# Row maxima from bf16 copies of keys and queries, two heads as a pair

### Which function is being tuned?

```python
q = (hidden_states @ Wq).reshape(b, s, H, DK)      # b = 8, s = 512, H = 16, DK = 64
k = (hidden_states @ Wk).reshape(b, s, H, DK)
v = (hidden_states @ Wv).reshape(b, s, H, DK)
bias = jnp.transpose(rel_bias[buckets], (2, 0, 1))[None]
scores = jnp.einsum('bqhd,bkhd->bhqk', q, k) * SM_SCALE + bias
attn = jax.nn.softmax(scores, axis=-1)
out = jnp.einsum('bhqk,bkhd->bqhd', attn, v).reshape(b, s, H * DK)
return out @ Wo
```

### What was edited?

ScalarE makes bf16 copies of the high parts of keys and queries of both heads (`rounded_pair`, two instructions a slot). The row maxima's scores are computed from them: the matmul of head 0 contracts over partitions 0 to 63, that of head 1 over 64 to 127, and each of the four query tiles is done for both heads, one after the other, into the two banks. The wait for a free bank is now for both banks, ahead of head 0. In the slot the eight stand as (0, 1), (2, 3), (4, 5), (6, 7), and the weighted values of the second and third group follow each other directly. To make room, the logarithm of the sums shares `inv_sum`, and the residual input shares `x_in`. The scores wait for the placed high and low operands themselves, which the row maxima no longer read.

```diff
+        k_bf = sb("k_bf", [P, 2, S], BF16)
+        q_bf = sb("q_bf", [P, 2, S], BF16)
-        log_sum = sb("log_sum", [P, S])
-        x_res = sb("x_res", [P, NT, D])
...
                 def load_residual(b):
-                    sp.wait_ge(x1_ready, at(b, 1, 0))
-                    sp.dma_start(x_res[:, :, :], ...
+                    if b + 1 < B:
+                        sp.wait_ge(xn_ready, at(b + 1, 1, 1))
+                    else:
+                        sp.wait_ge(x1_ready, at(b - 1, 1, 1))
+                    sp.dma_start(x_in[:, :, :], ...
...
+                def rounded_pair(b, p):
+
+                    act.wait_ge(mx_mm, at(b, 8 * NP, 8 * (p - 1)))
+                    act.wait_ge(q_hi_ready, at(b, NP, p + 1))
+                    nc.scalar.activation(k_bf[:, p % 2, :], raw(k_hi[:, :]), ACT.Copy).then_inc(bf_ready, 1)
+                    nc.scalar.activation(q_bf[:, p % 2, :], raw(q_hi[:, :]), ACT.Copy).then_inc(bf_ready, 1)
...
-                    act.wait_ge(inv_ready, at(b, NP, p))
-                    nc.scalar.activation(log_sum[:, :], sums[:, :], ACT.Ln, scale=-1.0).then_inc(log_ready, 1)
+                    act.wait_ge(inv_refined, at(b, NP, p))
+                    nc.scalar.activation(inv_sum[:, :], sums[:, :], ACT.Ln, scale=-1.0).then_inc(log_ready, 1)
...
                     exponentials(b, p, 3)
                     if project:
                         high_queries(b, p + 2)
+                        rounded_pair(b, p + 2)
...
                 def row_maxima(b, p, tiles):
 
                     for i in tiles:
-                        h, t = i // NT, i % NT
+                        h, t = i % 2, i // 2
...
                 def maxima_scores(b, p, tiles):
 
                     for i in tiles:
-                        h, t = i // NT, i % NT
+                        h, t = i % 2, i // 2
                         if i == 0:
-                            pe.wait_ge(a0_placed, at(b, 64 * NP, 64 * (p + 1)))
+                            pe.wait_ge(bf_ready, at(b, 2 * NP, 2 * (p + 1)))
                             pe.wait_ge(m_placed, at(b, H, 2 * p))
-                        if i == 1 and p == 2:
-                            pe.wait_ge(v_copied, at(b, 2 * NT, 2 * NT))
-                        if i == NT:
-                            pe.wait_ge(a1_placed, at(b, 64 * NP, 64 * (p + 1)))
-                        if i >= 2:
-                            pe.wait_ge(mx_found, at(b, 8 * NP, 8 * p + i - 1))
-                        nc.tensor.matmul(MX[:, i % 2, :], qa[:, p % 2, h, t * P:(t + 1) * P],
-                                         kab[:, p % 2, h, 0, :], start=True, stop=True).then_inc(mx_mm, 1)
+                            if p == 2:
+                                pe.wait_ge(v_copied, at(b, 2 * NT, 2 * NT))
+                        elif h == 0:
+                            pe.wait_ge(mx_found, at(b, 8 * NP, 8 * p + i))
+                        nc.tensor.matmul(MX[:, h, :], q_bf[rows(h), p % 2, t * P:(t + 1) * P],
+                                         k_bf[rows(h), p % 2, :], start=True, stop=True).then_inc(mx_mm, 1)
...
                     scores_b(b, p, 2)
-                    if ahead:
-                        maxima_scores(b, p + 1, (2,))
                     if outputs:
                         denominators(b, p - 1, project)
                     if ahead:
-                        maxima_scores(b, p + 1, (3,))
+                        maxima_scores(b, p + 1, (2, 3))
...
                     if outputs:
                         weighted_values(b, p - 1, 1)
-                    if ahead:
-                        maxima_scores(b, p + 1, (6,))
                     if outputs:
                         weighted_values(b, p - 1, 2)
                     if ahead:
-                        maxima_scores(b, p + 1, (7,))
+                        maxima_scores(b, p + 1, (6, 7))
```

More of the change, by code:

```diff
@@ L218, in attention @@
         flip_bf = inv_sum.bitcast(BF16)[:, 0:P]
-        stats1 = log_sum[:, 0:6 * B * NT].rearrange("p (t s) -> p t s", s=6)
+        stats1 = sums[:, 0:6 * B * NT].rearrange("p (t s) -> p t s", s=6)
         lines_bf = x_out[0:H].rearrange("p t d -> p (t d)").bitcast(BF16)[:, 0:N1]
@@ L271, in attention @@
         b_placed = stream_sem("b_placed", 64 * NP)
+        bf_ready = stream_sem("bf_ready", 2 * NP)
         mx_mm = stream_sem("mx_mm", 8 * NP)
@@ L522, in load_x @@
                     sp.wait_ge(xn_ready, at(b, 1, 0))
+                    if b >= 2:
+                        sp.wait_ge(x1_ready, at(b - 2, 1, 1))
                     sp.dma_start(x_in[:, :, :], x[bass.ds(b, 1)].rearrange("o (t p) d -> p (o t) d", p=P)
@@ L526, in load_residual @@
                 def load_residual(b):
-                    sp.wait_ge(x1_ready, at(b, 1, 0))
-                    sp.dma_start(x_res[:, :, :], x[bass.ds(b, 1)].rearrange("o (t p) d -> p (o t) d", p=P)
+                    if b + 1 < B:
+                        sp.wait_ge(xn_ready, at(b + 1, 1, 1))
+                    else:
+                        sp.wait_ge(x1_ready, at(b - 1, 1, 1))
+                    sp.dma_start(x_in[:, :, :], x[bass.ds(b, 1)].rearrange("o (t p) d -> p (o t) d", p=P)
                                  ).then_inc(xr_landed, 16)
@@ L537, in slot @@
                     place_pair(b, p + 2)
-                load_residual(0)
                 place_pair(0, 0)
@@ L551, in _ @@
                             store_x1(b)
[L552 to L558, removed]
+                            if b + 2 < B:
+                                load_x(b + 2)
+                            else:
+                                load_residual(B - 1)
+                        elif (nb, p) == (0, 4):
+                            load_residual(b)
                 for p in LAST:
@@ L563, in _ @@
                 sp.wait_ge(x1_stored, at(B, 16, 0))
-                sp.wait_ge(x_landed, at(B, 16, 16))
+                sp.wait_ge(x_landed, at(B - 1, 16, 16))
             @block.gpsimd
@@ L738, in log_sums @@
                     act.wait_ge(sums_copied, at(b, NP, p + 1))
-                    act.wait_ge(inv_ready, at(b, NP, p))
-                    nc.scalar.activation(log_sum[:, :], sums[:, :], ACT.Ln, scale=-1.0).then_inc(log_ready, 1)
+                    act.wait_ge(inv_refined, at(b, NP, p))
+                    nc.scalar.activation(inv_sum[:, :], sums[:, :], ACT.Ln, scale=-1.0).then_inc(log_ready, 1)
                 def inverse_sums(b, p):
                     act.wait_ge(log_ready, at(b, NP, p + 1))
-                    act.wait_ge(inv_refined, at(b, NP, p))
-                    nc.scalar.activation(inv_sum[:, :], log_sum[:, :], ACT.Exp, scale=-1.0).then_inc(inv_ready, 1)
+                    nc.scalar.activation(inv_sum[:, :], inv_sum[:, :], ACT.Exp, scale=-1.0).then_inc(inv_ready, 1)
                 def copy_max_row(b, p, h):
@@ L813, in _ @@
                 high_queries(0, 0)
+                rounded_pair(0, 0)
                 for n in range(2 * H):
@@ L821, in _ @@
                 high_queries(0, 1)
+                rounded_pair(0, 1)
                 for p in FIRST:
@@ L928, in residual @@
                     dve.wait_ge(xr_landed, at(b, 16, 16))
-                    nc.vector.tensor_tensor(x_out[:, :, :], x_out[:, :, :], x_res[:, :, :],
+                    nc.vector.tensor_tensor(x_out[:, :, :], x_out[:, :, :], x_in[:, :, :],
                                             ALU.add).then_inc(x1_ready, 1)
@@ L1169, in scores_a @@
                     pe.wait_ge(p_ready, at(b, 4 * NP, 4 * p + u - 1))
+                    if u == 0:
+                        pe.wait_ge(a0_placed, at(b, 64 * NP, 64 * (p + 1)))
+                    if u == 2:
+                        pe.wait_ge(a1_placed, at(b, 64 * NP, 64 * (p + 1)))
                     for kt in (kt0, kt0 + 1):
```

### What does the profiler show before the change?

One profiled execution on the slowest core, in us unless ns is written; L12 is line 12 of the kernel. 1 busy time (PEld: TensorE's weight loads), 2 busy tenths in 40 slices (PEclk: granted clock), 3 DMA queues, 4 the chain that ended last, 5 costly groups with the idle time before them and its releaser, 6 DMA issues. The chain is left out here.

```text
span 1336.4 us, 19896 instructions
## 1 busy us (share of the span) xinstructions
PE 1206.5 (90%) x5619; PEld 708.9 (53%) x5619; DVE 954.7 (71%) x2466; ACT 663.0 (50%) x1081; POOL 748.3 (56%) x596
## 2 busy tenths in 40 slices
PE   4779999999999999999999999999999982599991
PEld 1354446444644464455445544654464432489991
DVE  5567885888588858876886788587858755356665
ACT  3536555555455546554556455555545542244440
POOL 1025663756576756675757666675657664334441
PEclk9689999999999999999999999999999996789996
DMA  7744452644364545554454444454536415422226
GB/s 202 229 101 103 103 129 65 150 108 109 81 148 97 115 93 122 115 131 93 113 115 113 113 109 99 107 127 97 120 84 149 99 28 187 121 60 64 65 62 199
DMA packets 112385, 151.23 MB, mean 113 GB/s; under 512 B 16668, under 2 KB 56492, under 8 KB 112200
## 3 DMA queue, kind: packets, MB, share of 16 engines
q1 hardware_dynamic: 107960, 141.04, 44.3%
q0 software_dynamic: 4320, 8.92, 2.0%
HBM read 35.12 MB, written 15.08 MB: 38 GB/s over the span
## 5 line engine op out<-in xcount | busy, mean ns | idle before, releaser
L583 POOL TENSOR_TENSOR half_sum<-probs 128x1024 f32<-128x1024 f32 x128 | 304.3, 2378 | 243.5 <-ACT probs L728 229.4
L886 DVE CUSTOM_DVE_ANT_0 ps<-ps,bias_qk 128x512 f32<-128x512 f32 x512 | 349.4, 705 | 69.5 <-PE ps L1126 59.9
L728 ACT ACTIVATE probs<-ps 128x1024 f32<-128x1024 f32 x256 | 256.6, 1022 | 83.5 <-DVE ps L897 79.3
L1200 PE MATMUL ps<-probs,v_sb 128*64 128x512 f32 x1024 | 279.6, 627 | 3.9 <-DVE o_sb L913 3.9
L897 DVE TENSOR_TENSOR ps<-ps,bias_kq 128x218 f32<-128x218 f32 (+1 forms) x512 | 197.0, 437 | 113.1 <-PE ps L1183 110.8
L1126 PE MATMUL ps<-kab,qa 128*128 128x512 f32 x512 | 211.5, 452 | 15.0 <-DVE row_max L886 14.5
L1126 PEld LDWEIGHTS ps<-kab,qa 128*128 128x128 f32 x512 | 91.5, 188 | 233.3 <-DVE row_max L886 131.2
L588 POOL TENSOR_TENSOR key_sum<-half_sum 128x512 f32<-128x512 f32 x128 | 183.3, 1432 | 55.1 <-PE ps L1220 46.2
L1171 PE MATMUL ps<-qa,kab 128*128 128x512 f32 x512 | 160.2, 414 | 2.8 <-ACT probs L728 2.8
L1183 PE MATMUL ps<-qb,kab 128*128 128x512 f32 x512 | 152.7, 400 | 0.0
L1502 POOL DMA_INDIRECT y_dram<-y_sb,rows x71 | 68.0, 958 | 100.2 <-ACT y_sb L1543 100.2
(11 more groups left out here) (212 smaller groups left out, 1826.0 us busy)
## 6 DMA issues: line engine op xcount, KB each, us to landing
kab<-k_hi SPq DMA_DIRECT2D x128, 256.0 KB
qa<-q_hi SPq DMA_DIRECT2D x256, 128.0 KB
kab<-k_lo SPq DMA_DIRECT2D x128, 128.0 KB
qb<-q_lo SPq DMA_DIRECT2D x128, 128.0 KB
rows<-rows_dram SPq DMA_DIRECT2D x71, 65.0 KB
y_in<-y_dram SPq DMA_DIRECT2D x8, 512.0 KB, 4.8
bias_qk<-line_bf_dram SPq DMA_DIRECT2D x1, 3584.0 KB, 14.2
w_raw<-w SPq DMA_DIRECT2D x8, 352.0 KB, 6.1
```

The costliest lines, as they stand in the source:

```text
L583: nc.gpsimd.tensor_tensor(half_sum[:, :], pr[:, 0:2, :].rearrange("p t s -> p (t s)"), pr[:, 2:4, :].rearrange("p t s -> p (t s)"), ALU.ad ...
L728: nc.scalar.activation(probs[:, p % 2, h, kt:kt + 2, :], ST[:, kt:kt + 2, :], ACT.Exp).then_inc(p_ready, 1)
L886: nc.vector.tensor_tensor_reduce(out=MX[:, i % 2, :], in0=MX[:, i % 2, :], in1=bias_qk[:, (2 * p + h) % H, off:off + S], scale=1.0, scalar ...
L1200: ins = nc.tensor.matmul(PV[rows(h), :], v_sb[:, kt, n * DK:(n + 1) * DK], probs[:, p % 2, h, kt, :], start=kt == 0, stop=kt == NT - 1)
```

### How long did it take before?

| what | value |
|---|---|
| time, median of 3 (lowest to highest) | 1341.3 us (1340.34 to 1341.36) |
| the profiled execution's own time, and its span | 1338.19 us, 1336.4 us |
| mean granted TensorE clock | 0.956 |
| busy share of the span: PE, DVE, ACT, POOL | 90%, 71%, 50%, 56% |
| row maxima's matmuls (L1126), 512 of them | 211.5 us busy, 452 ns each |
| row maxima on VectorE (L886), 512 of them | 349.4 us busy, 705 ns each, and 72.4 us for the readout |
| exponentials (L728), 256 of them | 256.6 us busy, 1022 ns each |

### What was predicted before the run?

TensorE was taken to bound the attention. Pairs save 1.1 us a slot; after copy delays, reduction waits and routing slots, about 0.6 us in 60 slots, 36 us, remains: 1305 us, range 1283 to 1332 us.

### Did it help?

New time over old: 1.0050, so close to no change.

| what | before | after |
|---|---|---|
| time, median of 7 | 1340.34 us | 1347.31 us (1344.53 to 1348.79) |
| ratio to before, 95% interval | | 1.0050 (1.0039 to 1.0062) |
| the profiled execution's own time, and its span | 1338.19 us, 1336.4 us | 1348.79 us, 1347.0 us |
| mean granted TensorE clock | 0.956 | 0.938 |
| busy share of the span: PE, DVE, ACT, POOL | 90%, 71%, 50%, 56% | 87%, 72%, 55%, 55% |

What follows compares the result with a forecast made beforehand.

Steps and rivals of the forecast that it cites:

- TensorE bounds the attention, so its saving comes off the slot: Attention slots: TensorE, busy 252.75 of 260 us, sets the time; its saving mostly shortens the slot until VectorE's chain takes over.
- A pair costs 0.35 to 0.43 us, 1.1 us less in a slot: Row-maxima matmuls: two heads side by side cost about one single; four pairs take 1.5 to 1.7 us, before 2.6 to 2.8.
- The bf16 copies delay the maxima by 0.2 to 0.3 us a slot: ScalarE: two added instructions of about 0.6 us ahead of the maxima's copies delay each slot by 0.2 to 0.3 us.
- TensorE must see both reductions done before the next pair: Row maxima: TensorE waits for two VectorE reductions, 2 x 0.705 us, before the next pair; counted against the saving, not priced separately.
- The shared buffers cost nothing: Residual and logarithm buffers: sharing should cost nothing, as their loads and reads lie a slot or more apart.
- The slots with routing, one or two in eight, gain little: Slots with routing work, one or two in eight: VectorE sets their length, so they gain little.
- 0.6 us was counted in 60 slots of 64: Whole attention: after the delays about 0.6 us is saved in each of 60 slots, 36 us in all.
- The strongest way to the other side: Pairs don't overlap, saving only 0.5 us a slot against 0.7 us costs: near 1354 us; slower by over 0.2%, chance 0.10.

### Why was the prediction wrong?

**The measured outcome** is 7 us slower (1347.31 us against 1340.34, ratio 1.0050), where 1305 us was forecast. The main cause is a hold of VectorE by GpSimd in one slot of eight, the one in which VectorE chooses the experts of the sequence before. In the changed kernel VectorE reaches two tiny routing instructions 0.16 us later against GpSimd, and they fall behind two long GpSimd instructions instead of one. They took 0.17 and 1.25 us before and 1.25 and 2.32 us after. TensorE waited 4.06 us instead of 1.83, its clock was half for the following 4 us and more in all seven sequences (before, in four of seven), and the slot grew from 18.3 to 21.1 us, seven times (0.6 us of it is a longer wait at its head, told next). With GpSimd made to start after them they took 0.17 and 0.22 us, and the changed kernel took 1309.66 us instead of 1347.31; the kernel before gained only 12.5 us by the same wait. The difference, 25 us, is what the change lost there.

**TensorE bounds the attention, so its saving comes off the slot: right in three slots of eight.** They shortened by 0.55 to 0.7 us. In the slots with extra work at their head the end of VectorE's list decides. There the low part of the queries, which the transposes need, stood behind a refinement that GpSimd's half sum held to 1.57 us, and TensorE waited 1.16 us instead of 0.55. With the two exchanged on VectorE in the slots ahead of these, the changed kernel gained 22.8 us and the old one 8.1: another 15 us that the change had lost. In the first slot of a sequence, which gained nothing either, TensorE waits 0.5 us at its end for the same low part, and not at all before; no run tried to take that wait away.

**A pair costs 0.35 to 0.43 us, 1.1 us less in a slot: right for the pairs, but not for their neighbours.** A pair costs 0.32 us start to start between other groups, and the eight matmuls of an ordinary slot went from 2.56 to 1.35 us. The matmuls beside them became slower, which the sum didn't hold: two of the scores take 0.56 or 0.57 us where they took 0.46, and a matmul of the projections at either side of a pair 0.33 or 0.34 where it took 0.23 or 0.24. That is 0.45 us a slot; 0.15 us came back as two groups of weighted values now follow each other. So an ordinary slot saves 0.8 us, 13.56 us against 12.78, once the bf16 copies are out of the way. The Trainium skill, "TensorEngine Tiling (Array Packing)", section "Key Properties", says that different tiles can execute in parallel and that a change of tiling mode drains the engine. The trace agrees: the two heads share 0.39 us, and the first full-height matmul behind a pair starts its successor after 0.34 us, where in the kernel before the same matmul behind a full-height one took 0.24 us.

**The bf16 copies delay the maxima by 0.2 to 0.3 us a slot: right in two slots of eight.** Moved behind the copies of the maxima in five slots of eight, they gave back 0.23 us in two of them, next to nothing in the other three, and 4 to 5 us in all.

**TensorE must see both reductions done before the next pair: a term for nothing.** With each matmul waiting for its own bank alone the kernel took 1346.91 us, with the same slots.

**The shared buffers cost nothing: not contradicted.** Between 240 and 1020 us no wait of the changed kernel is put down to the shared residual input or to its loads, and ScalarE's logarithm isn't seen to wait for its buffer; no run separates the shared buffers.

**The slots with routing, one or two in eight, gain little: this is the step that failed.** They were put down as VectorE's and priced at zero, as if VectorE's durations were fixed; one of them lost 2.84 us in seven sequences. The rest of the step is off as well: 0.6 us was counted in 60 slots of 64, though one or two in eight would have left 48 to 56, and only the 24 slots of three kinds gained about that. The old trace had the sign: a comparison of 64 numbers a row that took 1.25 us and ended with the GpSimd instruction beside it. There a shift of 0.16 us made the two instructions 2.15 us longer. The strongest way to the other side was sought in pairs that don't overlap, which the trace refutes.

**The size was about right without the holds, in part by luck.** About 36 us was expected of the change; with GpSimd's wait and the exchanged order on VectorE in both kernels it is worth 31.6 us. The 0.6 us a slot is near the 0.55 us measured in two ordinary slots, but what took the rest of the 1.1 us was the copies and the slower neighbours of the pairs, and not the wait for both reductions.

### What carries over to other kernels?

Before you price a change by the busy share of the engine that sets the time, look for short VectorE instructions with long durations, and set them beside GpSimd's timeline: those that ended together with a GpSimd instruction here were held, and what they cost after the change hung on 0.16 us. A wait that kept GpSimd back for half a microsecond was worth far more than it cost, above all as TensorE's idle time was also followed by a lower clock. When a saving on one engine doesn't arrive, compare the kernel slot by slot: a mean hides that some slots gained as planned and one lost it all.

### What did the runs show of the hardware?

- A VectorE conversion of 128x8 numbers took 1.25 us and a comparison of 128x64 took 2.32 us, the same in all seven sequences, beside GpSimd instructions of 1.27 and 2.34 us; apart from them 0.17 and 0.22 us. The refinement of 128x512, two operands from SBUF, took 0.71 us when it started ahead of GpSimd's next instruction and 1.57 us when it started 1.0 us before the end of a half sum. An instruction with one operand from PSUM (the low part of the queries, 0.69 us) was not held beside the half sum. GpSimd was held the other way: its key sum took 1.62 us when the refinement had started 0.24 us ahead of it, and 1.28 us otherwise. The Trainium skill, "SBUF — State Buffer", section "SBUF: two separate sides", says that VectorE and GpSimd share a pair of ports as an exclusive lock, that a VectorE instruction needs it in a two-port mode or with two SBUF inputs (the latter only against a GpSimd instruction that reads SBUF), and that the one that starts second waits for the whole instruction. These traces agree for the comparison, the refinement and the key sum. The conversion has one input, and no trace here shows whether it ran in such a mode.
- After 4.06 us of waiting TensorE was granted half its clock for the next 4.03 us (0.50), and the slot behind it averaged 0.92; over the 5.1 us behind the wait the clock was 0.50 to 0.52 in all seven sequences. In the kernel before, a wait of 1.83 us at that place was followed by a stretch at 0.67 in four sequences and at 1.00 in three; the slot took 18.9 us in the four and 17.3 or 17.7 us in the three. With the wait cut to 0.89 us the whole slot ran at 1.00.
- Two matmuls of 64 rows, on separate halves of the partitions and into separate banks, took 0.39 us together, as one of them would. The pair held up the next group for 0.32 us from start to start, where two full-height ones took 0.54 us.
